# Perceiver block: cross attention scores from two fp32r halves, two groups placed in the two 64-row halves of the array

### What does this kernel compute?

```python
def _L0_xattn_ref(query, key, value, Wq, Wk, Wv, Wo):     # DIM 512, 32 heads, 8 key/value heads, head dim 16
    q = (query @ Wq)...                                   # 16 batches x 32 rows
    k = (key @ Wk)...; v = (value @ Wv)...                # 16 batches x 512 keys
    scores = einsum('bhqd,bhkd->bhqk', q, k) * 16 ** -0.5
    return einsum('bhqk,bhkd->bhqd', softmax(scores), v)... @ Wo

x = x + _L0_xattn_ref(_layernorm(x), ctx_4096, ctx_4096, Wq, Wk, Wv, Wo)   # the part that is changed
x = x + _L0_attn_ref(_layernorm(x), ...)                                   # causal self attention with rope
x = x + _L0_ffn_ref(_layernorm(x), ...)                                    # 3-bit weights
```

### Which lines change?

Keys, queries and maxima are split in two fp32r halves instead of three bf16 parts. Three pairings are left (high x high, high x low, low x high), 48 rows, and the maximum takes 4 rows. The stack of an even group lies on partitions 0 to 63 and that of an odd group on 64 to 127, and the two matmuls of a pair are issued next to each other. Each contracts 64 rows: 48 of scores, 4 of the maximum, and unused rows that are zero. Since the first scores now read the maximum's rows too, GpSimd clears these before a qstack slot is used again. DMA bytes of the keys stay (64 rows of 4-byte words instead of 128 rows of 2-byte ones in each copy). The order of the matmuls changes where slots are paired (all but the last two): both scores of a pair wait for the maxima of the pair before, and both second scores for both exponentials before.

```diff
-K_PART = (0, 0, 0, 1, 1, 2)
-Q_PART = (0, 1, 2, 0, 1, 0)
+K_PART = (0, 0, 1)
+Q_PART = (0, 1, 0)
+PAIRS = G // 2
+SIDE = P // 2
+SLOT_ROW = (0, HD, 3 * HD)
+COPIES = [(SIDE * h + SLOT_ROW[s], SIDE * h, K_PART[s], Q_PART[s]) for s in range(3) for h in range(2)]
...
-                    for part, done in enumerate((k_high, k_mid, k_low)):
+                    for part, done in enumerate((k_high, k_low)):
                         sp.wait_ge(done, split)
                         stack_keys(m, part)
...
-            def key_parts(m, trip):
-                wait(pool, k_res, 1, m, 1, trip)
-                nc.gpsimd.tensor_tensor(kparts[:, m % 2, 1], kres[:], zeros[:], ALU.add).then_inc(k_mid, 1)
-                wait(pool, k_mid, 1, m, 1, trip)
-                nc.gpsimd.tensor_tensor(kparts[:, m % 2, 2], kres[:], kparts[:, m % 2, 1], ALU.subtract).then_inc(k_low, 1)
+            def clear_rows(m, trip):
+                wait(pool, st_ready, G, m, G, trip)
+                wait(pool, mpart_ready, 2, m, 4, trip)
+                for h, row in enumerate((MROW, SIDE + MROW)):
+                    if h:
+                        wait(pool, rows_cleared, 2, m, 1, trip)
+                    clear = nought[row:row + MROWS].unsqueeze(2).to_broadcast([MROWS, PAIRS, P])
+                    nc.gpsimd.tensor_tensor(qstack[row:row + MROWS, :, m % 4], clear, clear, ALU.add).then_inc(rows_cleared, 1)
...
             def opening():
+                pool.wait_ge(sel_first, 16)
+                for i in range(2):
+                    nc.gpsimd.tensor_copy(kstack[:, i], sel[:].unsqueeze(2).to_broadcast([P, PAIRS, KEYS])).then_inc(first_sel, 1)
+                    if i == 0:
                         pool.wait_ge(wv_high, 1)
                         nc.gpsimd.tensor_tensor(wkv_l[:, 1], wkv_raw[:, 1], wkv_h[:, 1].bitcast(F32), ALU.subtract).then_inc(wv_split, 1)
...
-                nc.scalar.activation(qstack[STACK:ROWS, HALF * half:HALF * half + HALF, m % 4],
-                                     m_rows[STACK:ROWS].unsqueeze(1).to_broadcast([MROWS, HALF, P]),
-                                     ACT.Copy).then_inc(mrows_ready, 1)
+                for row in (MROW, SIDE + MROW):
+                    nc.scalar.activation(qstack[row:row + MROWS, 2 * half:2 * half + 2, m % 4],
+                                         m_rows[row:row + MROWS].unsqueeze(1).to_broadcast([MROWS, 2, P]),
+                                         ACT.Copy).then_inc(mrows_ready, 1)
...
             def key_residue(m, trip):
-                nc.vector.tensor_tensor(kres[:], b_k[:], kparts[:, m % 2, 0], ALU.subtract).then_inc(k_res, 1)
+                nc.vector.tensor_tensor(kparts[:, m % 2, 1], b_k[:], kparts[:, m % 2, 0].bitcast(F32), ALU.subtract).then_inc(k_low, 1)
...
+            def score(n, g, trip):
+                side = SIDE * (g % 2)
+                nc.tensor.matmul(score_bank(n, g, trip)[:], qstack[side:side + SIDE, g // 2, n % 4],
+                                 kstack[side:side + SIDE, n % 4, g // 2], start=True, stop=True).then_inc(s_ready, 1)
+
+            def scores_turned(m, first, groups, trip):
+                wait(pe, exp_ready, G, m, first if groups == 2 else first - 1, trip)
...
+                for a in range(KT):
+                    for g in range(first, first + groups):
+                        side = SIDE * (g % 2)
+                        last = nc.tensor.matmul(b_c[g % 2][:, P * a:P * a + P], kstack[side:side + SIDE, m % 4, g // 2, P * a:P * a + P],
+                                                qstack[side:side + SIDE, g // 2, m % 4], start=True, stop=True)
+                        if a == KT - 1:
+                            last.then_inc(st_ready, 1)
...
-                        wait(pe, max_ready, G, n, g - 1 if looped(trip) or n < B - 2 else g, trip)
-                        nc.tensor.matmul(score_bank(n, g, trip)[:], qstack[0:STACK, g, n % 4], kstack[0:STACK, n % 4, g],
-                                         start=True, stop=True).then_inc(s_ready, 1)
+                        if not paired(n, trip):
+                            wait(pe, max_ready, G, n, g, trip)
+                            score(n, g, trip)
+                        elif g % 2 == 0:
+                            wait(pe, max_ready, G, n, g, trip)
+                            score(n, g, trip)
+                            score(n, g + 1, trip)
+                    if g % 2 == 0 and paired(n, trip) and live(n - 1, trip):
+                        scores_turned(n - 1, g, 2, trip)
```

More of the change, by code:

```diff
@@ L85, in constants @@
     group_of_row = (np.arange(P)[:, None] // HD == np.arange(G)[None, :]).astype(np.float32)
[L87 to L90, removed]
+    sel = np.zeros((P, PAIRS), np.float32)
+    for h in range(2):
+        for row in range(MROWS):
+            sel[SIDE * h + MROW + row, np.arange(PAIRS) % 2 == row % 2] = 1.0
     return {"rope": rope, "causal": causal, "group_mask": group_of_row,
@@ L121, in perceiver @@
         cT_l = sb("cT_l", [P, C, KEYS], F32R)
-        kparts = sb("kparts", [P, 2, 3, KEYS], BF16)
-        kres = sb("kres", [P, KEYS])
+        kparts = sb("kparts", [P, 2, 2, KEYS], F32R)
+        sel = sb("sel_sb", [P, PAIRS])
+        nought = sb("nought", [P, PAIRS])
         vT = sb("vT", [P, KEYS])
         vaug = sb("vaug", [P, 4, KT, G, VW])
-        kstack = sb("kstack", [P, 4, G, KEYS], BF16)
-        qstack = sb("qstack", [P, G, 4, P], BF16)
-        zeros = sb("zeros", [P, KEYS], BF16)
+        with nc.sbuf_tensor("kstack", [P, 4, PAIRS, KEYS], F32R) as kstack, nc.sbuf_tensor("qstack", [P, PAIRS, 4, P], F32R) as qstack:
+            pass
+        kstack_words = sb("kstack_words", [P, 4 * PAIRS * KEYS])
+        qstack_words = sb("qstack_words", [P, PAIRS * 4 * P])
         negmax = sb("negmax", [P, 2, G])
-        maxres = sb("maxres", [P, 2, HALF])
-        mwide = sb("mwide", [P, 2, P], BF16)
-        mparts = mwide[:, :, STACK:ROWS].rearrange("p h (k j) -> p h k j", k=3)
+        mwide = sb("mwide", [P, 2, P], F32R)
+        mparts = mwide[:].rearrange("p i (h w) -> p i h w", h=2)[:, :, :, MROW:MROW + MROWS].rearrange("p i h (k j) -> p i h k j", k=2)
         rden = sb("rden", [P, 2, G])
@@ L143, in perceiver @@
         wnorm = sb("wnorm", [P, NGRP])
-        region = sb("region", [P, 11264])
+        region = sb("region", [P, 12288])
         def carve(sizes):
@@ L173, in perceiver @@
         old_raw = wkv_raw[:].rearrange("p i c n -> p (i c n)")
-        old_kstack = kstack[:].rearrange("p i g n -> p (i g n)").bitcast(F32)
+        old_kstack = kstack_words[:]
         xnT_h, xnT_l = cT_h, cT_l
@@ L185, in perceiver @@
         vbd = by_tile(vaug[:].rearrange("p i a g d -> p (i a g d)")[:, 0:2048]).rearrange("p t (b n) -> p t b n", b=BPT)
-        q2T = by_tile(qstack[:].rearrange("p g i n -> p (g i n)").bitcast(F32)).rearrange("p t (b n) -> p t b n", b=BPT)
+        q2T = by_tile(qstack_words[:]).rearrange("p t (b n) -> p t b n", b=BPT)
         smax = sb("smax", [P, TILES, BPT, G])
         ssum = sb("ssum", [P, TILES, BPT, G])
-        scratch = kstack[:, 2:4].rearrange("p a g n -> p (a g n)").bitcast(F32)
+        scratch = kstack_words[:, 2 * PAIRS * KEYS:]
         eps = sb("eps_sb", [P, 1])
@@ L303, in first_queries_part, with paired @@
         def first_queries_part(eng, part):
[L305 to L308, removed]
+            for row, side, _, q_part in COPIES:
+                if q_part == part:
+                    eng.dma_start(qstack[row:row + HD].rearrange("p g b n -> p g (b n)").bitcast(F32),
+                                  qparts[side:side + SIDE, part, 0:BPT].rearrange("p b r t -> p (b r t)").bitcast(F32)).then_inc(first_queries, 16)
         def score_bank(n, g, trip):
             return b_x if g % 2 and (looped(trip) or n < B - 2) else b_s
+        def paired(n, trip):
+            return looped(trip) or n < B - 2
         def value_bank(n, trip):
@@ L358, in stack_keys @@
             def stack_keys(m, part):
-                for s in range(SLOTS):
-                    if K_PART[s] == part:
-                        sp.dma_start(kstack[HD * s:HD * s + HD, m % 4], kparts[:, m % 2, part]).then_inc(kstack_loaded[m % 4], 16)
+                for row, side, k_part, _ in COPIES:
+                    if k_part == part:
+                        sp.dma_start(kstack[row:row + HD, m % 4].bitcast(F32), kparts[side:side + SIDE, m % 2, part].bitcast(F32)).then_inc(kstack_loaded[m % 4], 16)
             def stack_queries(m, trip):
-                for s in range(SLOTS):
-                    sp.dma_start(qstack[HD * s:HD * s + HD, :, m % 4],
-                                 qparts[:, Q_PART[s], 4 * trip + m].rearrange("p r t -> p (r t)")).then_inc(qstack_loaded[m % 4], 16)
+                for row, side, _, q_part in COPIES:
+                    sp.dma_start(qstack[row:row + HD, :, m % 4].bitcast(F32),
```

(86 more changed lines are left out.)

80 lines of the change are left out of this document (33 added, 47 removed).

### What does the profiler show before the change?

The page is one execution under the profiler, slowest core; times in us unless marked ns, Lnnn a source line. Parts: engine busy times, 40 slices in busy tenths (PEclk is TensorE's granted clock), DMA queues, the critical chain, the costliest instruction groups (busy, mean ns, idle before and its releaser), DMA issues.

```text
span 333.8 us, 7965 instructions
## 1 busy us (share of the span) xinstructions
PE 307.5 (92%) x2759; PEld 227.0 (68%) x2762; DVE 221.3 (66%) x391; ACT 187.3 (56%) x370; POOL 111.2 (33%) x201
## 2 busy tenths in 40 slices
PE   6875799879989999999999997899999998999996
PEld 2573797557767777777777775667557766766664
DVE  3561479857777788778778776475764379767552
ACT  4442134648868778768778687377667322345230
POOL 1400031842513422432432341215710416561320
PEclk9995699979999999999999999799999999999999
DMA  6999420966877868968976989849300000000002
GB/s 204 389 175 215 118 48 20 209 173 91 197 181 116 202 145 143 213 182 98 221 179 100 218 162 161 234 70 224 116 1 4 0 8 6 9 6 6 3 31 94
DMA packets 38619, 41.50 MB, mean 124 GB/s; under 512 B 19088, under 2 KB 33424, under 8 KB 36368
## 3 DMA queue, kind: packets, MB, share of 16 engines
q1 hardware_dynamic: 38160, 40.80, 57.4%
q10 hardware_dynamic: 432, 0.33, 0.6%
HBM read 24.07 MB, written 1.05 MB: 75 GB/s over the span
## 4 chain that ended last, share of the span: by engine, by line
PE 66%; DMA 15%; DVE 8%; ACT 3%; POOL 3%; issue 2%; SPq 1%; ACTq 0%; DVEq 0%; POOLq 0%
PE b_d L1019 8%; DMA kstack<-kparts 7%; PE b_c L1093 7%; PE b_s L1057 5%; DMA cx<-in_ctx_dram 4%; PE b_c L1042 4%; DMA qstack<-region 3%; PE b_k L994 3%; PE b_k L995 3%; PE b_k L996 3%; PE b_v L994 3%; PE b_v L995 3%; PE b_v L996 3%; PE b_x L1057 3%; DVE negmax L797 2%
## 5 line engine op out<-in xcount | busy, mean ns | idle before, releaser
L601 ACT ACTIVATE region<-b_c 128x512 f32<-128x512 f32 x128 | 74.7, 598 | 39.1 <-PE b_d L1019 19.0
L797 DVE TENSOR_REDUCE negmax<-b_s 128x1 f32<-128x512 f32 x72 | 49.7, 690 | 57.5 <-PE b_s L1057 56.1
L1093 PEld LDWEIGHTS b_c<-qstack,kstack 108*128 108x128 bf16 x512 | 32.7, 99 | 26.9 <-ACT region L601 13.2
L1093 PE MATMUL b_c<-qstack,kstack 108*128 108x128 bf16 x512 | 50.7, 222 | 0.0
L994 PE MATMUL b_k<-cT_h,wkv_h 128*128 128x512 f32 x64 | 37.7, 589 | 7.0 <-DVE cT_l L847 5.5
L815 DVE TENSOR_TENSOR cT_l<-cx,cT_h 128x512 fp32r<-128x512 f32 x56 | 42.2, 753 | 1.9 <-ACT cT_h L621 1.2
L797 DVE TENSOR_REDUCE negmax<-b_x 128x1 f32<-128x512 f32 x56 | 38.2, 683 | 3.6 <-PE b_x L1057 3.6
L1057 PE MATMUL b_s<-kstack,qstack 96*128 96x512 bf16 x72 | 28.3, 392 | 12.2 <-DMA kstack<-kparts 5.9
L484 POOL TENSOR_TENSOR mwide<-negmax,zeros 128x4 bf16<-128x4 f32 x32 | 6.8, 212 | 94.2 <-DVE negmax L797 94.2
L621 ACT ACTIVATE cT_h<-cx 128x512 fp32r<-128x512 f32 x56 | 35.2, 628 | 5.4 <-DMA cx<-in_ctx_dram 5.3
L994 PE MATMUL b_v<-cT_h,wkv_h 128*128 128x512 f32 x64 | 36.1, 564 | 0.4 <-POOL wkv_l L564 0.4
(11 more groups left out here) (356 smaller groups left out, 607.3 us busy)
## 6 DMA issues: line engine op xcount, KB each, us to landing
cx<-in_ctx_dram SPq DMA_DIRECT2D x15, 1024.0 KB, 5.8
kstack<-kparts SPq DMA_DIRECT2D x96, 128.0 KB, 4.9
qstack<-region SPq DMA_DIRECT2D x72, 32.0 KB, 3.0
cx<-in_ctx_dram SPq DMA_DIRECT2D x4, 256.0 KB, 5.0
region<-in_L_xattn_Wq_dram SPq DMA_DIRECT2D x1, 1024.0 KB, 9.3
cx<-in_L_xattn_Wo_dram SPq DMA_DIRECT2D x1, 1024.0 KB, 8.4
cx<-in_L_attn_Wq_dram SPq DMA_DIRECT2D x1, 1024.0 KB, 6.5
region<-in_L_attn_Wo_dram SPq DMA_DIRECT2D x1, 1024.0 KB, 7.0
```

The lines of the kernel that those rows point to most:

```text
L601: nc.scalar.activation(pT[:, g], b_c[g % 2][:].rearrange("p (a n) -> p a n", a=KT), ACT.Exp, scale=SCALE).then_inc(exp_ready, 1)
L797: nc.vector.tensor_reduce(negmax[:, n % 2, g:g + 1], score_bank(n, g, trip)[:], AX, ALU.max, negate=True).then_inc(max_ready, 1)
L1093: last = nc.tensor.matmul(b_c[g % 2][:, P * a:P * a + P], kstack[0:ROWS, m % 4, g, P * a:P * a + P], qstack[0:ROWS, g, m % 4], start=True, ...
```

### How long did it take before?

| | |
|---|---|
| Time, median of 3 (lowest to highest) | 332.54 us (332.06 to 334.11) |
| Profiled execution: its own time | span 333.8 us |
| PE busy / PE weight loads busy | 307.5 us (92%) / 227.0 us (68%) |
| DVE / ACT / POOL busy | 221.3 / 187.3 / 111.2 us |
| Chain that ended last | PE 66%, DMA 15%, DVE 8%, ACT 3%, POOL 3% |
| Second scores (L1093), 512 matmuls, busy / mean | 50.7 us / 222 ns |
| Row maximum (L797), 128 reductions, mean | 690 ns (b_s), 683 ns (b_x) |
| Exponential (L601), 128 activations, mean | 598 ns |
| POOL middle and low part of the keys (L475, L477), mean | 1162 ns, 1183 ns |
| PE waits for the keys' DMA into kstack, 77 to 250 us | 4.2 us in 2 waits |
| Start of the product with the values (L1019), two batches in a row | 160.14 us, 172.33 us |
| DMA kstack from kparts | x96, 128.0 KB each, 4.9 us to landing |

### Faster or slower?

Slower: a run takes 20.0% more time than it did.

| | before | after |
|---|---|---|
| Time, median | 332.3 us (330.32 to 334.11) | 397.88 us (395.43 to 406.17) |
| Ratio, 95% interval | | 1.1998 (1.1902 to 1.2095) |
| Span of the profiled execution | 333.8 us | 396.6 us |
| Mean granted clock over the span (1.00 is 2.4 GHz, 0.50 is 1.2 GHz) | 0.968 | 0.914 |
| One slot (distance between starts of the product with the values) | 12.19 us | 11 distances from 75.7 to 259.1 us: eight of 16.5 to 16.7 us, two of 18.0 us, one of 14.96 us |

The kernel got 20% slower. A few views show most of it. First the page: busy times, then the granted clock in the 40 slices of the span, then the groups that answer to the table and to the earlier trace rows (busy, mean ns of one, idle before and its releaser).

The account below looks back on a forecast made before the run. TensorE's issue was taken to bound a 12.19 us slot, with DVE next at 11.3 us or so. 0.8 us for each of 14 paired slots (11 us) and 2 us of DMA waits gave 332.5 - 11 - 2 = 320 us, range 307 to 337.

Parts of the forecast that it names:

- 12 us of gain: Whole kernel: 11 us from paired slots and 2 us from kstack DMA waits off 332.5 us, giving 320 us.
- TensorE bounds a slot of 12.19 us: Steady part: PE busy all of 18.00 us, DVE 14.67 and ACT 13.81, so TensorE's issue sets the slot.
- The pairs save about 1.0 us of TensorE a slot: Paired slots: only first scores halve in full, second scores go from 1.9 to 1.7 us; PE falls to 11.1 us.
- A load of fp32r weights costs more: Second scores: loading 128 columns of fp32r weights shows 199 ns against 99 ns for bf16.
- the 0.105 us taken from the transposes: Second scores: 128 columns of four-byte data at 0.105 us against 0.06 in bf16; 16 pairs cost 1.7 us.
- VectorE idles, and TensorE with it, some 0.4 us at three to four pair boundaries: Each slot: both score banks must be read before the next pair, so DVE's 9.9 us become about 11.3 us.
- ScalarE's doubled copies of the maxima fit into idle time: ScalarE in each slot: the doubled copies, like GpSimd's clearing, were taken to fit into idle time.
- The waits for the DMA into kstack go: Keys' parts skip two GpSimd operations (2.3 us), taking most of 4.2 us of waits; 2 us counted.
- The last two slots, which are not paired, were put at nothing: End of the kernel: the sum counts 0.8 us for each of 14 paired slots and has no term for unpaired ones.
- The rival for slower: Halves' weight loads don't overlap: second scores 3.4 us instead of 1.9, about 340 us; chance of over 1% slower 0.22.

### Why was the prediction wrong?

The main cause of the slowdown: the new order of the work makes TensorE wait once in each of the paired slots, 1.63 us, for two exponentials, and behind such a wait the granted clock falls to 0.50 (in 10 of 11 slots between 75.7 and 259.1 us). Of the 65.6 us between 332.3 and 397.9 us, 45.8 us went with one reordering on ScalarE (exponentials ahead of the copies of the maximum's rows, 352.1 us). They split into 22.2 us of clock (seven matmuls put into each wait, clock 0.89 to 1.00, 375.7 us) and 23.6 us of waiting, the rest of the step to 352.1 us. The remaining 19.8 us are what the two fp32r halves and the pairs cost with that wait gone, where the prediction had 12 us of gain.

The points of the prediction, one by one:

- TensorE bounds a slot of 12.19 us. Right for the kernel before, and the reason why each new wait counted in full: at 18.00 of 18.00 us busy there was nothing to hide it in.
- The pairs save about 1.0 us of TensorE a slot. This step failed in size. The halves do work at once: both scores of a pair start at 154.21 us. The Trainium skill says in "TensorE: Matmul & The Clock Gate", Part 3 (Packing small matmuls), that matmuls placed on different tiles of the array run concurrently. The trace agrees. But two scores took 0.33 us instead of 0.45 (the prediction had them halved), eight second scores 0.49 instead of 0.47 (the prediction had 0.42), and the next projection 0.34 instead of 0.23, which the prediction had left out. So 1.16 us stayed 1.16 us. A part of the last term is the order and not the operands' form: with bf16 parts in the new order that projection took 0.31 us (169.76 to 170.07), now that short matmuls stand ahead of it instead of a score of 512 columns.
- Over a slot TensorE's work even grew by about 0.5 us. With ScalarE's order put back a slot took 13.3 us, of which 0.64 us are the gap at the wait for the maxima. About 0.24 us of the growth lie in the pair behind the value product (1.40 us there, 166.77 to 168.17), and about 0.1 us at each of the two transposes of the output ahead of a pair (0.31 instead of 0.21 us and 0.23 instead of 0.12 us).
- A load of fp32r weights costs more (199 against 99 ns). Right, and the serial price was larger than the 0.105 us taken from the transposes: with the order before the change a second score in fp32r cost 0.148 us, a slot took 15.8 us and the kernel 388.0 us. The pairing bought back what the operands' form had cost, and hardly more. The Trainium skill, "TensorE: Matmul & The Clock Gate", section "Weight-path perf modes", has the fast weight load on where 128 weights are loaded and the input type is not FP32. If fp32r counts as FP32 there, the durations fit: 99 ns for a bf16 load before, 204 ns for the second scores' loads after, and 188 ns with ScalarE's order put back and the clock up. No run here shows the mode itself.
- VectorE idles, and TensorE with it, some 0.4 us at three to four pair boundaries. TensorE waited for the maxima at one boundary in a slot, 0.48 us, since its own work had not shrunk to where the others would bind.
- ScalarE's doubled copies of the maxima fit into idle time. This step failed worst. The sum of ScalarE's busy time (13.81 of 18.00 us) leaves room for them, but the prediction did not follow its order, and had no term for the new wait for two exponentials. The copies (0.78 us) were moved ahead of the first two exponentials, wait for the whole value product, and TensorE now asks for both exponentials right behind the scores, where before it asked for one, and had a score and three projections (0.9 us) to do first. The bf16 kernel with only the new order took 356.9 us, 24.6 us more through waits, at a clock of 1.00.
- The clock was not in the sum or in the rivals. The kernel before already showed the effect once, behind a wait of 3.28 us for a DMA, with scores of 0.61 and 0.63 us instead of 0.38; I counted the wait and not what followed:

```profile
209.79 0.61 PE L1057 MATMUL b_s<-kstack,qstack 96*128 96x512 bf16 x1 [3.28 <-DMA kstack<-kparts]
...
211.93 0.63 PE L1057 MATMUL b_x<-kstack,qstack 96*128 96x512 bf16 x1
```

- The waits for the DMA into kstack go. Right: none is left between 70 and 260 us (5.9 us in 3 waits before).
- The last two slots, which are not paired, were put at nothing. With ScalarE's order put back, a score and the four second scores behind it took 0.82 us there (253.64 to 254.46), and 0.44 us before the change (243.61 to 244.05). For the 16 groups of the two slots that is about 6 us, an estimate from these rows.
- The rival for slower was that the weight loads of the two halves don't overlap, so that 32 second scores cost 0.105 us each and the kernel ends at 340 us. It is not what happened: in the paired slots a second score cost 0.061 us, and the loss came from the wait and the clock, for which that rival had no term.

Both sides of the clock's dependence were tried, in one run each. One matmul in each wait (1.6 us down to 1.2 us) brought 397.9 to 378.4 us and the clock to 0.97. With bf16 parts, a wait of 1.3 us left the clock at 1.00 and one of 1.8 us brought it to 0.94. Why one wait is followed by a fall and the next of the same length is not, and how much the fp32r operands add at equal waits, stays open. Of the 19.8 us, about 11 us lie in the last four distances between value products (59.7 us instead of 48.8 us), of which the two unpaired slots explain the 6 us above, and about 7 us in the 11 before them; the rest was not traced further.

### What carries over to other kernels?

On an engine that is busy all the time, a reordering has to be judged by the waits that it places, one by one: for each wait, which instruction of the other engine releases it, and what stands ahead of that one in its queue. For TensorE a wait has two prices, its length and what the clock does behind it; here the second was as large as the first, and matmuls of no use in the wait took it back. Two groups in two halves of the array are worth only what the operands' form leaves: where the weights change every 128 columns, take the price of a matmul together with its weight load, from rows of the same form, and price its neighbours again too.

### What did the runs show of the hardware that was not expected?

- The granted clock fell 0.6 to 1.8 us after the wait, while TensorE was busy again (wait until 163.81, clock 0.50 from about 165.6 to 172.4 us), and in most slots came back after about 3.4 us. The loss is thus paid by matmuls further on, and busy shares don't show it: TensorE counted as busy through it.
- Waits of 1.2 to 1.9 us in a TensorE that is otherwise busy were enough for it, but not each time: with waits of about 1.6 us the clock fell in 10 of 11 slots, with bf16 parts and 1.8 us in 7 of 11, with 1.2 us in 2 of 11.
- More work made the kernel faster: 84 matmuls that compute nothing of use, put into TensorE's waits, 22.2 us less.
- A second score of 64 rows by 128 columns in fp32r costs 0.148 us alone and 0.061 us in pairs that alternate between the two halves, more than the factor of two that two halves suggest.
